# A fused chain of four adapter layers on one core: the order of GpSimd's gathers around the first two turns

## The edit

Of w3's first twelve pairs GpSimd gathered eleven in the setup (0 to 10) and the twelfth behind u's selection for turn 0. Now it gathers nine in the setup (0 to 7 and 15) and four behind that selection (8 to 11). Before turn 1's loop it gathered pairs 12 to 15 and then V's rows of turn 1; now V's rows come first, and pairs 12 to 14 after them.

```diff
             plus_wb(3)
-            gather_w3(range(5, W3_FIRST - 1))
+            gather_w3(range(5, 2 * QUAD))
+            gather_w3(range(W3_FIRST + W3_TURN - 1, W3_FIRST + W3_TURN))
 
             pool.wait_ge(code_set, 1)
             pool.wait_ge(setup_act, ACT_DONE["gu1"])
             for h in range(2):
                 place_u(0, h)
-            gather_w3(range(W3_FIRST - 1, W3_FIRST))
+            gather_w3(range(2 * QUAD, W3_FIRST))
...
             pool.wait_ge(z_done, 2)
             place_u(1, 1)
             pool.wait_ge(y_done, 2 * QUAD)
-            gather_turn(0)
             fetch_v(1)
+            gather_w3(range(W3_FIRST, W3_FIRST + W3_TURN - 1))
             for i in range(1, QUADS - 1):
```

## The computation

```python
x = x + x @ W_base.T + (((x @ Wt.T) @ A[e0].T) @ B_w[e0].T) @ Wp.T * scaling[e0]
x = x + x @ W.T + ((x @ A1[e1].T) @ Bm[e1].T) * scalings[e1]
x = x + einsum('bct,bcd->bdt', x, w2[e2])
x = x + einsum('bct,bcd->bdt', x, w3[e3])      # 200 matrices w3, 8 matrices w2
```

## Baseline

| what | value |
|---|---|
| time, median of 3 runs (range) | 178.84 us (178.47 to 179.05) |
| the profiled execution's own time | 171.9 us |
| its span | 170.2 us |
| PE busy | 160.8 us, 94% |
| DVE, ACT, POOL busy | 93.0, 47.1, 82.2 us |
| chain that ended last | PE 92%, DMA 3%, issue 3% |
| w3 gathers (L344) | 32, mean 1001 ns on POOL |
| V gathers (L353) | 16, mean 967 ns on POOL |

### One profiled run, no edit

One profiled execution on the slowest core, in us unless ns is written; L12 is line 12 of the kernel. 1 busy time (PEld: TensorE's weight loads), 2 busy tenths in 40 slices (PEclk: granted clock), 3 DMA queues, 4 the chain that ended last, 5 costly groups with the idle time before them and its releaser, 6 DMA issues.

```text
span 170.2 us, 6406 instructions
## 1 busy us (share of the span) xinstructions
PE 160.8 (94%) x2361; PEld 124.4 (73%) x2361; DVE 93.0 (55%) x221; ACT 47.1 (28%) x90; POOL 82.2 (48%) x194
## 2 busy tenths in 40 slices
PE   5799996999999779999999999999999999999993
PEld 5578644767876576877888788868778887887683
DVE  5588863869957347437734843681678346243010
ACT  3235203584204220322215024202422240332110
POOL 3328774276257727734782677267448006600000
DMA  4899930136447568335932863383358312433113
GB/s 148 281 346 324 318 101 23 62 126 248 137 129 249 172 235 306 90 133 191 287 118 69 292 204 142 123 287 107 131 177 306 122 38 103 123 123 123 65 62 123
DMA packets 17915, 28.69 MB, mean 169 GB/s; under 512 B 3496, under 2 KB 5928, under 8 KB 17896
## 3 DMA queue, kind: packets, MB, share of 16 engines
q1 hardware_dynamic: 15584, 23.21, 40.6%
q0 software_dynamic: 2304, 5.25, 10.3%
q10 hardware_dynamic: 8, 0.00, 0.0%
HBM read 18.75 MB, written 9.70 MB: 167 GB/s over the span
## 4 chain that ended last, share of the span: by engine, by line
PE 92%; DMA 3%; issue 3%; SPq 1%; POOL 0%; ACT 0%
PE o_ps L837 67%; PE y_ps L837 21%; DMA w_sb<-in_L_cond_W_dram 3%; PE y_ps L917 1%; PE y_ps L850 1%; PE y_ps L890 1%; PE y_ps L930 0%; SPq L244 0%; POOL w_sb L379 0%; SPq L247 0%; PE y_ps L961 0%; ACT o_sb L541 0%
## 5 line engine op out<-in xcount | busy, mean ns | idle before, releaser
L837 PE MATMUL o_ps<-g,yy 128*128 128x512 f32 (+1 forms) x384 | 89.0, 389 | 0.0
L837 PEld LDWEIGHTS o_ps<-g,yy 128*128 128x128 f32 x384 | 70.5, 188 | 20.3 <-issue 5.3
L365 POOL COPY u_sel<-u_tab 128x64 f32 x128 | 29.8, 253 | 37.6 <-PE o_ps L837 26.8
L344 POOL DMA_INDIRECT w_all<-in_L_cond_weights_dram,w_rows x32 | 32.0, 1001 | 11.8 <-issue 9.2
L708 DVE TENSOR_TENSOR yy<-y_all,yy 128x512 fp32r<-128x512 f32 x32 | 22.3, 701 | 26.8 <-ACT yy L464 24.0
L464 ACT ACTIVATE yy<-y_all 128x512 fp32r<-128x512 f32 x32 | 20.0, 629 | 55.9 <-PE o_ps L837 24.2
L747 DVE COPY o_sb<-o_ps 128x512 f32<-128x512 f32 x15 | 10.4, 692 | 24.2 <-PE o_ps L837 20.2
L701 DVE COPY y_all<-y_ps 128x512 f32<-128x512 f32 x32 | 19.9, 682 | 3.6 <-PE y_ps L837 3.6
L353 POOL DMA_INDIRECT v_sel<-v_table,v_rows x16 | 15.5, 967 | 9.7 <-PE o_ps L837 4.0
L837 PE MATMUL y_ps<-p_now,x_raw 64*64 64x64 f32 x1024 | 17.3, 220 | 0.4 <-issue 0.4
L837 PEld LDWEIGHTS y_ps<-p_now,x_raw 64*64 64x64 f32 x1024 | 16.0, 135 | 1.7 <-issue 1.1
(11 more groups left out here) (118 smaller groups left out, 107.2 us busy)
## 6 DMA issues: line engine op xcount, KB each, us to landing
x_raw<-in_x_dram SPq DMA_DIRECT2D x16, 512.0 KB
out_dram<-o_sb SPq DMA_DIRECT2D x14, 512.0 KB, 3.2
w_sb<-in_L_cond_W_dram SPq DMA_DIRECT2D x4, 256.0 KB, 5.4
wb_sb<-in_L_cond_W_base_dram SPq DMA_DIRECT2D x4, 256.0 KB, 4.2
wp_sb<-in_L_cond_Wp_dram SPq DMA_DIRECT2D x2, 512.0 KB, 7.4
wt_sb<-in_L_cond_Wt_dram SPq DMA_DIRECT2D x1, 1024.0 KB
v_table<-v_tab SPq DMA_DIRECT2D x4, 256.0 KB, 2.9
out_dram<-o_sb SPq DMA_DIRECT2D x3, 256.0 KB, 2.0
```

Source lines behind the costliest of these rows:

```text
L344: pool.indirect_dma_start(out=w3_all[:, j, :], out_offset=None, in_=w3_flat, in_offset=bass.IndirectOffsetOnAxis(ap=w3_rows[:, j:j + 1], a ...
L365: nc.gpsimd.tensor_copy(u_sel[2 * h + u][:, :, b, RANK * part:RANK * part + RANK], u_tab[:, :, bass.ds(e, 1), :].rearrange("p k a r -> p k ...
L837: return nc.tensor.matmul(dst, lhsT, rhs, start=start, stop=stop)
```

## Timing with the edit

The kernel now needs 4.2% more time.

The changed kernel takes 180.21 us in the median of 10 executions (178.22 to 181.61), the kernel before 177.64 us in the median of 10 (171.7 to 179.1). The executions of the kernel before lie in two groups, 171.7 to 174.6 and 177.5 to 179.1, and the ratio of 1.0425 (interval 1.035 to 1.0501) sets the changed kernel against the lower one, to which the profile of before belongs, while the three of 178.84 us in the median belong to the upper one. The change makes the kernel slower: by 4% in this ratio, by 1.4% between the two medians. The profiled execution after took 180.95 us; its span is 178.8 us against 170.2.

What follows compares the result with a forecast made beforehand. TensorE was taken to bound the kernel, with 92% of the chain. Waits gave nothing; a shorter hole gave 178.84 - 0.6 = 178.2 us, or 176.9 with it gone; likeliest was 178.4 us, between 177.0 and 179.5.

Steps and rivals of the forecast that it cites:

- the three ways: Outcome for the whole kernel: faster by over 0.3% had a chance of 0.41, within 0.3% 0.43, slower 0.16.
- three more gathers behind u's selection are free: Turn 0, GpSimd's list: 3.8 us of gathers fit into 4.24 us idle; V's rows still start at about 45.7 us.
- the two gathers fewer in the setup gain nothing: Setup: the two gathers stand ahead of a copy of u that waits for its table anyway; nothing gained.
- V's rows would be had earlier: Turn 1: the second of V's gathers ends at about 57.5 us instead of 59.50, two microseconds earlier.
- TensorE wouldn't wait for them: Turn 1: TensorE comes to V's rows at 63.64, right behind the mix, without waiting; by waits alone worth nothing.
- a late instruction load behind V's rows and the store: TensorE's 1.92 us hole mid-reduction: if this causes it, moving half a megabyte out saves a third, about 0.6 us.
- The way to a slower end that was named: Just ahead of the hole, V's rows meet turn 0's first store and lengthen it by 1.0 us, for 179.8 us.

Runs made afterwards that it cites:

- before, another execution: The kernel before the change, nothing altered, traced once more: 172.97 us in one run, span 171.0 us.

## Afterwards

### Why the prediction was wrong

The change made the kernel slower, 180.21 us in the median against 177.64, with a ratio of 1.0425 (interval 1.035 to 1.0501). 178.4 us had been forecast, with slower as the least likely of the three ways. That 178.4 lies only 1% below 180.21 is luck: the forecast set out from times of 178.84 us and from the rows of an execution of 171.9 us, and where its steps had a cost of nothing the traces show 8.6 us more.

The main cause is that the change puts software gathers of GpSimd (its indirect DMAs) beside stretches of small matmuls on TensorE, which then come only a few at a time. It does so in two places. The mix behind turn 0's first reduction (here: the first mix) took 5.05 us more with the matrices behind it and 1.57 us more at the lower clock that followed; with 1.03 us less ahead of it and 0.70 us less behind it, 4.9 us are left. Turn 1's reduction and what stands behind it took 3.7 us more: V's rows have to wait until turn 0's have been used, so the gathers that now stand behind them slide from beside the long matmuls into that reduction. Taken apart, with V's rows moved ahead of the gathers alone the kernel took 180.96 us where the kernel before took 177.25, and with the setup part alone (four gathers behind u's selection, V's rows back behind the other three gathers) 174.79. From turn 0's first reduction to the end, which leaves out what the setup took, the traces show 4.8 and 3.2 us more than before, and 9.6 for the whole change.

How long that reduction takes, from its first matmul to the mix behind it, follows the end of the last gather in the kernels that were traced (times in us from the start of the span):

| kernel | reduction starts | last gather ahead of the mix ends | reduction takes |
|---|---|---|---|
| a turn of the loop before | 76.21 | 72.48 | 1.03 |
| V first, three gathers held back | 60.72 | 60.68 | 1.23 |
| setup part alone | 60.76 | 61.23 | 2.19 |
| before | 57.78 | 59.50 | 3.64 |
| before, another execution | 57.37 | 59.09 | 4.35 |
| plain loads for the first four gathers | 56.83 | 60.55 | 5.37 |
| a turn of the loop, four gathers moved into its reduction | 76.58 | 81.83 | 5.55 |
| changed kernel | 62.67 | 66.38 | 5.57 |
| V first alone, four gathers behind | 62.69 | 67.65 | 7.11 |

Where a gather ends inside the reduction, the reduction ends 1.65 to 2.63 us behind it; only in the turn of the loop with the moved gathers it is 0.30 us, as all but the last of the 64 matmuls had come out in pulses by then.

Point by point:

- That three more gathers behind u's selection are free, because GpSimd's list has 4.24 us of idle time to take their 3.8 us: right for the list (V's rows of turn 0 started at 46.71 us and TensorE took them at 58.30), wrong for the kernel. The four gathers there ran from 37.69 to 42.41 us, beside the first mix, which with the token matrices behind it took 6.61 us instead of 1.56; the lower clock behind it added 1.57 us to the long matmuls. This is the step that failed first: it counted only who waits for GpSimd, and put at nothing what a gather does to the engine beside it. With plain loads of as many bytes, from fixed rows, in their place the stretch took 1.56 us again, and the kernel 173.54 us instead of 180.21.
- That the two gathers fewer in the setup gain nothing: probably wrong, but not settled. Turn 0's first reduction began at 37.3 to 38.2 us in the four traces with nine gathers in the setup, and at 38.1 to 43.7 us in the four with eleven. In the latest of these ScalarE and TensorE stood still until 1.6 and 2.3 us after the setup's last gather.
- That V's rows would be had earlier, and that TensorE wouldn't wait for them: right. The second of V's gathers ends 0.35 us behind the first of turn 2's token matrices, where before it was 2.1 us. What the step left out is where the three gathers go that V's rows overtake: they ran from 62.94 to 66.38 us, in the middle of turn 1's reduction.
- That the hole in turn 1's reduction, TensorE's idle time of 1.92 us in it, may be a late instruction load behind V's rows and the store: wrong in its cause. Neither from 58 to 60.6 us in the trace of before nor from 39 to 43.4 us after the change is a packet of an instruction queue listed. The hole belongs to the gathers, as the table shows: before the change they were V's own two, and moving V ahead put three gathers of w3 in their place. With V's rows first and those three held back until the reduction was done, the reduction took 1.23 us and had no hole.
- The way to a slower end that was named, V's rows meeting the first store of turn 0, isn't the one that came: with V's rows first and the three gathers held back, V's rows met the store, and the reduction had no hole. The same gathers then broke up the mix behind it, and the kernel still took 178.43 us against 173.25.

The loop confirms the direction: with the gathers of four turns moved from the long matmuls into the reductions, the kernel took 198.44 us in one run, and the span grew by 26.3 us, 6.6 us a turn.

The Trainium skill, DMA: Bandwidth & Descriptors, section SWDGE vs HWDGE vs iDMA, says that descriptors of GpSimd's DMAs are computed by software on GpSimd and written to rings in SBUF, and that DMAs issued from SP or ACT never touch this path. The trace agrees in so far as plain loads from SyncE's queue made no pulse where gathers did.

Two things stay open. Which step of a gather holds the other engines was not tried: that their instructions are what is late is read from idle times with no release, on TensorE, ScalarE and VectorE. And what lengthens the setup in some executions isn't shown. With eleven gathers there, one execution of the kernel with V's rows first had a hole of 3.83 us and the lower clock behind it; that such holes make up the spread of the kernel before, 171.7 to 179.1 us, would fit, but none of its executions near 178 us was traced.

### What to carry to other kernels

An engine with idle time can still set the time of another by what it issues: a gather of GpSimd cost nothing beside matmuls of 128x512, and held small matmuls to a few every 0.7 us. Look at what runs on TensorE while each gather runs, and lay gathers beside long instructions; where a plain load can do the same, prefer it there: plain loads of as many bytes held nothing up beside the same matmuls. When an order is changed to have one transfer earlier, look where the transfers that it overtakes end up, above all if the first one has to wait.

### What the runs showed of the hardware

Beside software gathers small matmuls came in pulses of one to six records, 0.70 to 0.77 us apart or twice that, in every kernel that was traced. Where the gathers were under way already, the pulses began after 32 to 47 records of a stretch of small matmuls, and they lasted until 0.2 to 1.3 us after the last gather's end on GpSimd. Long matmuls (128x512, 0.24 us apart) showed no gap beside the same gathers, and small ones none beside plain loads or beside GpSimd's copies. ScalarE had its own delays beside gathers: in the changed kernel its copy of z, whose matmuls had ended at 38.84, began at 43.41, 1.0 us behind the last gather, where before the change it began 0.1 us after them. The granted clock of TensorE fell from 1.00 to 0.50 while the pulses of the changed kernel still came, at 42 and at about 65.9 us, where TensorE's idle times ahead had been 0.46 and 1.13 us at the longest; behind the first mix it was back by 50 us, and 5.67 us of long matmuls had become 7.24.
